# One slot constant of an attention loop: the transposition of the row maxima goes from place 0 to place 1

## The chip, the cores and the metric

The kernel runs on one core of a Trainium2 chip. The time is device microseconds of one launch; three runs of the kernel before are shown, and one execution was taken by the profiler. The engines are named as in the profile: PE (TensorE), DVE (VectorE), ACT (ScalarE), POOL (GpSimd), SP (SyncE, which here only starts DMAs).

## The reference

Two post-norm layers on x of 8 sequences x 256 tokens x 256 channels, float32. Only the first step of layer 0 is touched: causal attention with 16 heads of size 8 on the first 128 channels.

```python
q = einsum('bte,hde->bhtd', xs, wq); k = ...; v = ...
wei = einsum('bhtd,bhsd->bhts', q, k) * 8 ** -0.5
wei = softmax(where(causal, wei, -inf))
out = einsum('bhts,bhsd->bhtd', wei, v)
x = layernorm(x + pad(out))
```

After it come an expert-choice MLP with 16 experts, a gated scan over the tokens and a top-2 mixture of 8 experts with a shared one, each followed by a layer norm. They are as before.

## The kernel before, in words

`attention` works through the 8 sequences in a software pipeline of stages s = -2 to 7. A stage has 12 places (k = 0 to 11), and each engine has its own written-out order of them: one loop over s and k in the program of PE, one in ACT's, one in DVE's, one in POOL's. Nothing reorders at run time; an engine that meets a wait stops, and all behind it on that engine stops too. In stage s the sequences are at different steps:

- Sequence s: pass A. `scores_a(s, k)` (L698 to L717) makes a bank of scores on PE at every place, `maxima(s, k)` (L536) takes the row maxima of that bank on DVE (L543). There are two banks (abank), so PE can be at most two ahead of DVE.
- Sequence s+1: `qkv` on PE at places 1 and 2 (L787), `qkv_out` on ACT (copies L416 and L420), `qk_rest` (L568) at places 1 and 2 and `qk_parts` (L578 to L590) at places 2 and 5 on DVE. These split q and k into bfloat16 parts. `fill` transposes them on PE (L798), and `fill_out` copies them out on ACT (L446, kT) and DVE (L599, qT).
- Sequence s-1, after all 12 maxima: `neg_max` on DVE (L547 to L563, five small dependent instructions, the last is L559) turns the maxima into three bfloat16 parts `nm`. `nm_rows_T` on PE (L758 to L764) waits for them and transposes them into a PSUM bank, `nmT_out` on ACT (L399 to L402) copies that to SBUF, and SP, which waits for the copy (L265), starts two DMAs (L267) that put the rows beside qT. Then pass B, `scores_b` (L719 to L731, three banks), computes the scores less their row maxima, ACT takes the exponentials (`exps`, L429), POOL cuts off what lies above the diagonal (`cut`, L343 to L349), and `values` multiplies with v on PE.
- `LAG = 3`: `scores_b` of sequence s-1 begins at place 3 of stage s; at places 0, 1 and 2 it does the last three chunks (9, 10, 11) of sequence s-2.

The two orders around the change, shortened:

```python
# PE (L833 to L854), place k of stage s
scores_a(s, k)
if k == NMT_SLOT: nm_rows_T(s - 1)
if k in (1, 2): qkv(s + 1, k - 1)
...
scores_b(b, kb)      # k < 3: sequence s-2, chunk 9 + k; else s-1, chunk k-3
# ACT (L470 to L485)
if k == NMT_SLOT: nmT_out(s - 1)
if k in (1, 2): qkv_out(s + 1, k - 1)
...
exps(b, kb)
```

On DVE `neg_max` stands at place 0 ahead of `maxima(s, 0)` whatever NMT_SLOT is. On POOL the order within a stage is `scales(s-3)`, `cut(s-2, 1, 2, 6)` (which waits for the exponential of chunk 11), `cut(s-1, 0, 0, 2)` and so on. The transposition, QKV and the other users of the two banks `misc` keep one order among themselves (`free_bank`); the transposition comes first of a stage in it, ahead of `qkv`. Stage 1 is the first with a transposition; the one of the last sequence stands behind the loop (L860 on PE, L495 on ACT). In stage 2 POOL also does `bias_parts` (L331 to L341). Statistics of the layer norm come on DVE from stage 3 on.

Of the kernel before, what the change touches and what calls it, by code (L numbers as in the profile page):

```python
# [32 lines left out]
KS = SLOTS * HD  # L33
KM = KS + 3

NMT_SLOT = 0
STAT_SLOT = 0
REST_SLOTS = (1, 2)
NORM_SLOT = 2
# [82 lines left out]
def attention(nc, m, x_in, Wq, Wk, Wv, r0_w, r0_b, e0_w, e0_b, W1, b1, rms_w, r1_w, w_gate, w_up, w_down,  # L122
              sw_gate, sw_up, sw_down):

    with ExitStack() as ctx:
# [269 lines left out]
        def _(act):  # L395
# [3 lines left out]
            def nmT_out(b):  # L399
                act.wait_ge(nmT_ps, b + 1)  # L400
                at_least(act, nm_rows, 32 * b)
                act.copy(nmT[:, :], misc[NMT % 2][:, :].bitcast(BF16)[0:48, 0:T]).then_inc(nmT_sb, 1)  # L402
# [64 lines left out]
            for s in range(-2, NB):  # L467
                def has(n):
                    return uses(s)[n]
                for k in range(12):  # L470
                    if k == NMT_SLOT and has(NMT):
                        nmT_out(s - 1)
# [217 lines left out]
        def _(pe):  # L690
# [7 lines left out]
            def scores_a(b, k):  # L698

                n = 12 * b + k  # L700
                u, c, par, pairs = chunk(k)
                bank = abank[n % 2]
                if n == 0:
                    pe.wait_ge(q_zero, 2)
                if c == 0:

                    pe.wait_ge(k_sb, 4 * b + 2 * u + 2)
                    pe.wait_ge(q_sb, 8 * b + 4 * u + 4)
                at_least(pe, a_max, n - 1)
                w = P if c < 2 else T  # L710
                t = 0 if c < 2 else 1
                pe.matmul(bank[:, :].rearrange("p (h s) -> p h s", h=len(pairs))[:, :, w - P:w], ident_b[:, :],  # L712
                          causal[:, 0:len(pairs), :], start=True, stop=False, skip_group_check=True)
                for j, pair in enumerate(pairs):
                    mm = pe.matmul(bank[:, j * w:(j + 1) * w], qT[:, b % 2, par, pair, t * P:(t + 1) * P],  # L715
                                   kT[:, b % 2, pair, 0:w], start=False, stop=True, skip_group_check=True)
                mm.then_inc(a_ps, 1)  # L717
# [40 lines left out]
            def nm_rows_T(b):  # L758
                free_bank(b - ahead[NMT], NMT)
                pe.wait_ge(nm_tok, b + 1)  # L760
                for t in range(TT):
                    mm = pe.transpose(misc[NMT % 2][:, :].bitcast(BF16)[0:48, t * P:(t + 1) * P],
                                      nm[:, t, :, :, :].rearrange("p a i r -> p (a i r)"), ident_b[:, :])
                mm.then_inc(nmT_ps, 1)  # L764
# [65 lines left out]
            for s in range(-2, NB):  # L830
                def has(n):
                    return uses(s)[n]
                for k in range(12):  # L833
                    if 0 <= s < NB:
                        scores_a(s, k)
                    if k == NMT_SLOT and has(NMT):
                        nm_rows_T(s - 1)
# [821 lines left out]
```

## Time and profile before

| | |
|---|---|
| runs | 489.25, 485.38, 489.18 us; median 489.18 |
| profiled execution | 489.26 us, span 487.5 us |
| mean granted TensorE clock | 0.907 of full |
| busy, share of the span | PE 395.2 us (81%), DVE 372.6 (76%), ACT 207.0 (42%), POOL 168.8 (35%) |
| attention | from 0 to some 204 us; stages 1 to 7 from 40.5 to 174 us |

Times in the rows are microseconds from the span's start. A row of the timeline is start, duration, engine, line, operation, out<-in, shape, how many were merged, and in brackets how long the engine had been idle and what ended that. The starts of back-to-back DVE rows lie closer than their durations, since the durations include the pipeline's emptying.

### The profile page before, as it was taken

The page shows a single profiled execution, that of the slowest core. Times are in us where ns is not written, and L with a number is a line of the kernel's source. Part 1 is how long each engine was busy: PE and PEld are TensorE (multiplying, and loading weights), DVE is VectorE, ACT ScalarE, POOL GpSimd, SP SyncE. Part 2 cuts the span into 40 slices and gives each one's busy share as a digit, 9 for nine tenths or more (in the row PEclk, how much of TensorE's full clock was granted, in tenths as well). Part 3 has the DMA queues.
Part 4 walks back from the last instruction along what each step waited for, and adds up shares of the span by engine and source line. Part 5 has one row for each costly group of instructions (what it writes and reads, how often), then busy time and mean ns, then how long its engine had stood idle before and what let it go on. Part 6 is the DMA issues. An engine that isn't in the chain of part 4 may idle for free. (4 is left out here: it accounts for less than half of the span.)

```text
span 487.5 us, 8407 instructions
## 1 busy us (share of the span) xinstructions
PE 395.2 (81%) x2879; PEld 310.7 (64%) x2879; DVE 372.6 (76%) x1169; ACT 207.0 (42%) x444; POOL 168.8 (35%) x277
## 2 busy tenths in 40 slices
PE   3566788988978967667189487999999999999991
PEld 1344556656656734545067467888888888888881
DVE  1588889999999835488756977778879779778775
ACT  2214557666765757367034264242223333233221
POOL 8700314323332344187212322122234334334332
PEclk9989999999999989597559887599999999999997
DMA  6920000000000000000000000000001001001001
GB/s 203 280 75 3 2 3 4 1 3 4 1 5 1 3 3 1 1 1 2 0 0 0 2 0 0 1 1 2 0 2 44 0 1 44 1 0 45 2 1 43
DMA packets 10474, 9.61 MB, mean 20 GB/s; under 512 B 1984, under 2 KB 9408, under 8 KB 10432
## 3 DMA queue, kind: packets, MB, share of 16 engines
q1 hardware_dynamic: 10432, 9.08, 6.2%
q8 instruction: 23, 0.38, 0.3%
q14 instruction: 19, 0.16, 0.1%
HBM read 6.79 MB, written 2.10 MB: 18 GB/s over the span
## 5 line engine op out<-in xcount | busy, mean ns | idle before, releaser
L1132 POOL TENSOR_TENSOR act_lo<-act_in,act_hi 128x256 fp32r<-128x256 f32 x72 | 51.8, 741 | 101.9 <-ACT act_hi L1222 52.0
L543 DVE TENSOR_REDUCE mx<-abank 128x2 f32<-128x512 f32 (+1 forms) x96 | 65.4, 686 | 5.4 <-PE abank L715 3.6
L348 POOL TENSOR_SCALAR_AFFINE_SELECT probs<-probs 128x1024 f32<-128x1024 f32 x32 | 35.3, 1104 | 92.2 <-ACT probs L429 92.2
L429 ACT ACTIVATE probs<-bbank 128x512 f32<-128x512 f32 x96 | 56.6, 606 | 21.5 <-PE bbank L729 21.4
L1530 PE MATMUL mm<-hT_hi,w_hi 128*128 128x512 f32 x144 | 59.3, 412 | 0.0
L1530 PE MATMUL mm<-hT_lo,w_hi 128*128 128x512 f32 x144 | 58.5, 406 | 0.0
L1530 PE MATMUL mm<-hT_hi,w_lo 128*128 128x512 f32 x144 | 58.1, 404 | 0.0
L1458 DVE SCALAR_TENSOR_TENSOR x<-dn,w,x 128x256 f32<-128x256 f32 x128 | 53.1, 477 | 1.1 <-PE dn L1530 0.9
L1439 DVE SCALAR_TENSOR_TENSOR half<-half,mm 128x512 f32<-128x512 f32 x36 | 24.7, 686 | 29.9 <-ACT half L1226 29.8
L1222 ACT CAST act_hi<-act_in 128x512 fp32r<-128x512 f32 x36 | 22.3, 621 | 47.8 <-DVE act_in L1443 47.8
L712 PE MATMUL abank<-causal,ident_b 128*128 128x256 bf16 (+1 forms) x96 | 31.2, 325 | 14.1 <-DVE mx L543 7.9
L1530 PE MATMUL dn<-w_hi,act_hi 128*128 128x256 f32 x144 | 40.6, 282 | 0.9 <-POOL act_lo L1132 0.9
L1530 PE MATMUL dn<-w_lo,act_hi 128*128 128x256 f32 x144 | 40.4, 281 | 0.0
L1530 PE MATMUL dn<-w_hi,act_lo 128*128 128x256 f32 x144 | 40.3, 280 | 0.0
L729 PE MATMUL bbank<-qT,kT 128*128 128x128 bf16 (+1 forms) x256 | 36.6, 250 | 3.4 <-DMA qT<-nmT 3.4
L715 PE MATMUL abank<-kT,qT 128*128 128x128 bf16 (+1 forms) x256 | 39.0, 257 | 0.0
L1226 ACT ACTIVATE half<-mm 128x512 f32<-128x512 f32 x36 | 21.5, 598 | 40.2 <-PE mm L1530 39.9
L1530 PEld LDWEIGHTS mm<-hT_hi,w_lo 128*128 128x128 f32 x144 | 28.1, 195 | 7.0
L1530 PEld LDWEIGHTS mm<-hT_hi,w_hi 128*128 128x128 f32 x144 | 28.0, 195 | 5.3
L1530 PEld LDWEIGHTS mm<-hT_lo,w_hi 128*128 128x128 f32 x144 | 28.1, 195 | 5.1
L599 DVE COPY qT<-misc 64x512 bf16<-64x512 bf16 x64 | 26.8, 418 | 5.2 <-ACT kT L446 3.2
L1099 POOL TENSOR_TENSOR rstd<-mv,half_neg 128x4 f32<-128x4 f32 x12 | 12.4, 1034 | 48.2 <-DVE mv L1316 48.2
(238 smaller groups left out, 937.0 us busy)
## 6 DMA issues: line engine op xcount, KB each, us to landing
x<-in_L_attn_x SPq DMA_DIRECT2D x8, 256.0 KB, 4.5
out<-x SPq DMA_DIRECT2D x8, 256.0 KB, 2.3
w<-in_L_ffn_w_down SPq DMA_DIRECT2D x1, 1024.0 KB, 10.3
w_nat<-in_L_attn_W SPq DMA_DIRECT2D x1, 512.0 KB, 6.1
e0w<-in_L_ffn_expert_w SPq DMA_DIRECT2D x1, 256.0 KB, 5.1
qT<-nmT SPq DMA_DIRECT2D x16, 12.0 KB
e0b<-in_L_ffn_expert_b SPq DMA_DIRECT2D x1, 128.0 KB, 5.9
w<-in_L_ffn_sw_gate SPq DMA_DIRECT2D x1, 128.0 KB, 3.7
```

The costliest lines, as they stand in the source:

```text
L348: pool.affine_select(out=part, in_=part, compare_op=ALU.is_ge, fill=0.0, base=0, pattern=[[0, 8], [1, P]], channel_multiplier=-1).then_inc ...
L429: act.activation(probs[:, u, k % 6, :], bbank[n % 3][:, :], ACT.Exp, scale=SCALE).then_inc(b_exp, 1)
L543: dve.tensor_reduce(mx[:, t, par, pairs[0]:pairs[-1] + 1], abank[n % 2][:, :].rearrange("p (h s) -> p h s", h=len(pairs)), AX.X, ALU.max). ...
L599: dve.tensor_copy(qT[rows, b % 2, par, 2 * f:2 * f + 2, :], fill_view(b, f)[rows, 0]).then_inc(q_sb, 1)
L712: pe.matmul(bank[:, :].rearrange("p (h s) -> p h s", h=len(pairs))[:, :, w - P:w], ident_b[:, :], causal[:, 0:len(pairs), :], start=True, ...
L715: mm = pe.matmul(bank[:, j * w:(j + 1) * w], qT[:, b % 2, par, pair, t * P:(t + 1) * P], kT[:, b % 2, pair, 0:w], start=False, stop=True, ...
L729: mm = pe.matmul(bank[:, j * w:(j + 1) * w], kT[:, b % 2, pair, s0:s0 + P], qT[:, b % 2, par, pair, t0:T], start=True, stop=True)
L1132: pool.tensor_tensor(act_lo[:, i % 2, at].bitcast(F32R), act_in[:, i % 2, at], act_hi[:, i % 2, at], ALU.subtract).then_inc(lo_ok, 1)
L1222: act.copy(act_hi[:, j % 2, :].bitcast(F32R), act_in[:, j % 2, :]).then_inc(hi_ok, 1)
L1439: dve.scalar_tensor_tensor(h, h, 1.0, gb[:, :], ALU.add, ALU.mult).then_inc(mul_ok, 1)
L1458: dve.scalar_tensor_tensor(x[:, n, :], d, share, x[:, n, :], ALU.mult, ALU.add).then_inc(dn_add, 1)
L1530: w = pe.matmul(dst, a[u].bitcast(F32R), b[v].bitcast(F32R), start=first and n == 0, stop=last and n == 2)
```

## The change

`NMT_SLOT` goes from 0 to 1. On PE `nm_rows_T(s-1)` then stands after `scores_a(s, 0)`, `scores_b(s-2, 9)` and `scores_a(s, 1)` instead of after `scores_a(s, 0)` alone, and still ahead of `qkv(s+1, 0)`. On ACT `nmT_out(s-1)` stands after `exps(s-2, 9)` instead of ahead of it, and still ahead of `qkv_out(s+1, 0)`. This holds in stages 1 to 7. DVE's, POOL's and SP's orders, all instructions and all buffers stay as they are.

```diff
-NMT_SLOT = 0
+NMT_SLOT = 1
 STAT_SLOT = 0
```

## Rows read from the trace of the kernel before

**Rows 1.** Busy time by stretch: stage 4, columns named in its first line.
```profile
core 0: us, PE busy (x) PEld busy (x) DVE busy (x) ACT busy (x) POOL busy (x), PEclk, DMA share, GB/s
...
98.55:118.30 19.75, 17.28 (x200) 12.41 (x200) 18.83 (x61) 13.00 (x28) 6.18 (x8) 1.00 0.01 2
```
**Rows 2.** Waits of PE from 20 to 175: us, times, longest.
```profile
PE misc L762 <- DVE nm L559: 10.1, 8, 1.9
```
**Rows 3.** Instructions of line 581: ns, shortest, median and longest.
```profile
L581 DVE COPY stacks<-stacks x16: 180/186/1092, 14.1 to 148.1; 128x128 bf16<-128x128 bf16 x16
```
**Rows 4.** Timeline of PE, start of stage 4.
```profile
98.63 0.27 PE L762 MATMUL misc<-ident_b,nm 128*48 128x128 bf16 x2 [1.27 <-DVE nm L559]
98.84 0.39 PE L729 MATMUL bbank<-qT,kT 128*128 128x256 bf16 x2
...
99.51 0.86 PE L787 MATMUL misc<-wT,in_T 128*128 128x384 f32 x2
...
100.75 0.81 PE L787 MATMUL misc<-wT,in_T 128*128 128x384 f32 x2
...
102.39 0.39 PE L729 MATMUL bbank<-qT,kT 128*128 128x128 bf16 x4
```
**Rows 5.** Timeline of ACT, the same stretch.
```profile
98.94 0.36 ACT L402 COPY nmT<-misc 48x256 bf16<-48x256 bf16 x1 [1.64 <-PE misc L762]
...
100.57 0.38 ACT L420 CAST stacks<-misc 128x256 bf16<-128x256 f32 x1
...
101.76 0.38 ACT L420 CAST stacks<-misc 128x256 bf16<-128x256 f32 x1
102.03 0.62 ACT L429 ACTIVATE probs<-bbank 128x512 f32<-128x512 f32 x1
```
**Rows 6.** Timeline of DVE and POOL, the same stretch.
```profile
102.51 0.28 DVE L578 CAST rest_b<-rest 128x256 bf16<-128x256 f32 x1
102.71 0.22 DVE L579 COPY stacks<-stacks 128x256 bf16<-128x256 bf16 x1
102.85 1.08 DVE L581 COPY stacks<-stacks 128x128 bf16<-128x128 bf16 x1
103.84 0.18 DVE L582 COPY stacks<-stacks 128x128 bf16<-128x128 bf16 x1
...
104.49 0.28 DVE L590 TENSOR_TENSOR stacks<-rest,rest_b 128x128 bf16<-128x128 f32 x1
...
102.71 1.17 POOL L348 TENSOR_SCALAR_AFFINE_SELECT probs<-probs 128x1024 f32<-128x1024 f32 x1 [0.93 <-ACT probs L429]
105.63 1.09 POOL L348 TENSOR_SCALAR_AFFINE_SELECT probs<-probs 128x1024 f32<-128x1024 f32 x1 [1.75 <-ACT probs L429]
```
**Rows 7.** Timeline of PE and DVE, start of stage 1.
```profile
40.59 0.27 PE L762 MATMUL misc<-ident_b,nm 128*48 128x128 bf16 x2 [1.26 <-DVE nm L559]
...
41.24 0.86 PE L787 MATMUL misc<-wT,in_T 128*128 128x384 f32 x2
...
42.71 0.42 DVE L568 TENSOR_TENSOR rest<-misc,stacks 128x256 f32<-128x256 f32 x1 [0.58 <-ACT stacks L420]
```
**Rows 8.** Timeline of PE, DVE and POOL, start of stage 2.
```profile
58.56 0.27 PE L762 MATMUL misc<-ident_b,nm 128*48 128x128 bf16 x2 [1.86 <-DVE nm L559]
...
59.58 1.59 PE L787 MATMUL misc<-wT,in_T 128*128 128x384 f32 x2
...
57.66 0.71 POOL L341 TENSOR_TENSOR e0b_low<-e0b_rest,e0b_mid 128x256 bf16<-128x256 f32 x1
57.88 0.53 DVE L559 CAST nm<-nmr 128x32 bf16<-128x32 f32 x1
...
61.78 0.42 DVE L568 TENSOR_TENSOR rest<-misc,stacks 128x256 f32<-128x256 f32 x1 [1.27 <-ACT stacks L420]
...
63.77 0.42 DVE L568 TENSOR_TENSOR rest<-misc,stacks 128x256 f32<-128x256 f32 x1 [0.81 <-ACT stacks L420]
...
64.44 1.08 DVE L581 COPY stacks<-stacks 128x128 bf16<-128x128 bf16 x1
```
**Rows 9.** One microsecond of stage 2: length, PE busy, PEclk, DMA share, GB/s.
```profile
60.00:61.00 1.00, 1.00 (x3) 0.50 0.04 12
```

## The prediction, made before the changed kernel was run

> **What bounds the kernel now.** The chain that ended last reaches back only into the second layer; it says nothing of the stretch that changes. So I read the busy time by stage first. In stage 4, which is like stages 3, 5 and 6, DVE is busy for 18.83 of 19.75 us and PE for 17.28, at full clock [rows 1]. The 0.9 us that DVE lacks are the pauses between dependent small instructions: no wait of DVE for another engine is listed in that stage. DVE sets the period there. Next the waits of PE: it stands idle for the row maxima's parts eight times, 10.1 us in all [rows 2]. That looks like the prize, but where DVE is the bound PE's idle time is no price. So the timelines: what comes behind the transposition, and does any of it hold up DVE? Two things do.
>
> First, a collision in stages 2 to 6. Line 581, a copy within SBUF on DVE, takes 186 ns as a rule and 1092 at worst [rows 3]; of 16, five are the long ones, one in each of these stages. In stage 4 DVE starts it at 102.85, POOL's select has begun at 102.71 and runs to 103.88, and the next copy starts at 103.84 [rows 6]. DVE is stopped until POOL has ended. Second, true waits in stages 1 and 2: line 568 waits there for ACT's cast behind QKV, 0.58 us in stage 1 [rows 7] and 1.27 and 0.81 in stage 2 [rows 8]. These stages have no statistics yet, so DVE gets there early.
>
> **The change, part by part.** Nothing is added or removed. The transposition itself can't start sooner or later: DVE's order is the same, and DVE's last part is what the transposition waits for [rows 4]. What moves ahead of it on PE are chunk 9 of pass B and the second bank of pass A. They take from 98.84 to 99.51, 0.67 us [rows 4], and now fill part of the 1.27 us of idling. Their inputs are there: the bank was read by the last maximum, which DVE does before the parts. So QKV starts at 98.84 instead of 99.51, and all of PE and ACT behind it, down to the exponential of chunk 11, comes 0.67 us sooner.
>
> ACT's copy of the rows now stands behind the exponential of chunk 9. PE's idling begins at 98.63 - 1.27 = 97.36, its early chunk takes 0.39 [rows 4] and the exponential 0.62, as the one at 102.03 does; it ends at 98.4, before the copy's 98.94 [rows 5]. The copy keeps its time, and so do SP's wait and its two DMAs, which are the only ones moved; SP has nothing else queued. The rows had landed by 102.39, when PE used them without a wait [rows 4]. PE will get there up to 0.67 us earlier and may wait, at most until 102.39 again, so this costs nothing against before. Behind that wait stand pass A's place 4 and a fill; DVE needs both only after its next maximum.
>
> *Stages 3 to 6.* The exponential of chunk 11 comes at 101.36 instead of 102.03 [rows 5], and the select 0.67 sooner: 102.04 instead of 102.71, with the 1.09 us of an unhindered one until 103.13 [rows 6]. DVE is not earlier: it reaches line 578 at 102.51. Line 578 is a cast within SBUF, like line 559's in stage 2, which took 0.53 us beside POOL's line 341 [rows 8]; so I let the cast stop too. Before, 0.34 us of work (102.51 to 102.85) was done ahead of the stop; now it comes behind. The copy of line 582 starts at 103.13 - 0.04 + 0.34 = 103.43 instead of 103.84: 0.41 us a stage, four stages, **1.64 us**. Bounds: nothing, if the select is held up as much by something else, and 0.67 a stage (2.68) if the cast slips through. That line 568 gets its cast sooner is worth nothing here; the cover, DVE's own queue, is full.
>
> *Stage 1.* There is no chunk 9 of an earlier sequence yet; what moves is the second bank of pass A, 40.79 to 41.24. QKV starts 0.45 us sooner [rows 7], so does line 568, and 0.13 of its 0.58 us of waiting stays. **0.45 us**; between 0 and 0.58.
>
> *Stage 2.* PE idled 1.86 us there, and then its clock fell: QKV took 1.59 us instead of 0.86 [rows 4, 8], the granted clock was 0.50 [rows 9], that is 1.2 GHz. With 0.67 us of work put into the gap, 1.2 us of idling is left, as in stages whose clock stayed at 1.00 [rows 1, 4]. If it stays up here, the steady timeline applies from the transposition at 58.56 on. QKV at 58.76; from its start to the end of its cast takes 1.44 us (99.51 to 100.95) [rows 4, 5], so the first line 568 starts at 60.2 instead of 61.78. The second QKV comes 1.24 later, 60.00, and its cast ends 1.39 later (100.75 to 102.14), so the second line 568 starts at 61.42 instead of 63.77 [rows 8]: **2.35 us**. The select moves as much, so the collision of line 581 [rows 8] stays as it is. If the clock falls all the same, the gain is 0.8 (QKV at 58.76 instead of 59.58) to 1.2; I call it 1.0. I take the full clock, the nearest row being stage 4.
>
> *Stage 7 and the rest.* Stage 7 has no QKV and no such copies; I give it 0. The eighth transposition stands behind the loop and doesn't move. Everything after the attention waits for its end, so a gain is passed on whole.
>
> Sum: 0.45 + 2.35 + 1.64 = 4.44 us against the profiled 489.26: 484.8 us. The median of the runs is 489.18, so the same holds against it.
>
> **The rivals.**
>
> (a) The clock falls in stage 2 anyway and the collisions only change places: 0.45 + 1.0 = 1.45, 487.8 us. For it: the rows hold one gap with a fall behind it (1.86 us) and shorter ones without, and nothing tells where between them the fall begins; and DVE's long stop might simply begin earlier, at line 578, by as much as it ends earlier. Against it: the 0.34 us of copies that then stand behind the stop are far less than the 0.67 by which it ends sooner.
>
> (b) Nothing moves: what PE gains, DVE's queue swallows in every stage, 489.3 us. The DVE waits in stages 1 and 2 speak against it.
>
> (c) The whole PE wait is on the path: seven eighths of 10.1 us [rows 2], 8.8 us, 480.4 us. DVE's 18.83 of 19.75 us speak against it.
>
> (d) Slower. The next select, 105.63 in stage 4, moves up with ACT's chain too, to 104.96, while DVE's last part (line 590, from 104.49 to 104.77) moves only 0.41, to 104.08 until 104.36 [rows 6]. 0.6 us lie between. If ACT gains that much more than DVE, DVE is stopped a second time, up to 1.09 us in each of stages 2 to 6: 5 x 1.09 = 5.45 against 4.44, 490.3 us. It decides where that select starts before line 590 does, 104.08. The Trainium skill speaks for this danger: "SBUF — State Buffer", section "Who interferes with whom", has it that a VectorE instruction with two inputs in SBUF, as line 590, also contends with a GpSimd instruction that reads SBUF, and that the one issued first holds the pair of ports for its whole length. By that rule the stop would be whole and not partial. No row shows line 590 itself stopped.
>
> **How the numbers follow.** The forecast has 0.60, (a) 0.17, (b) 0.11, (c) 0.05, (d) 0.07. The predicted time is 484.8. The forecast's own range is 483.4 (the cast slips through: 1.04 us more; some for the clock elsewhere) to 486.2 (the clock falls). The range takes in (a) and (b), 483.0 to 489.4, and leaves out (c), (d) and some tails. About 1% (4.9 us) can be told from no change: faster than 484.3 is (c) and somewhat over two fifths of the forecast, 0.05 + 0.26 = 0.31; slower than 494.1 is a tail of (d), 0.03; the rest is 0.66. The three runs shown differ by 3.9 us among themselves, so the sign is surer than the side of the 1% line.
>
> **What would show it.** Right: in stages 3 to 6 the transposition still follows the last part of the maxima, with some 0.6 us of PE idling instead of 1.27; QKV right behind it; the select about 0.67 us after the last statistics sooner than now; the long DVE instruction is line 578 with about 0.8 us in place of line 581 with 1.08; the period is 19.3 us. In stage 2 no clock of 0.50 and line 568 without its long waits. Wrong: a period of 19.7 us still, a cast at line 578 of 0.28 us with the select beside it, a second stop at lines 586 to 590, or PE waiting for the DMA beyond 3.5 us after ACT's copy.

## The result and the profile after

The changed kernel takes 482.84 us (median of 7 runs, 481.58 to 483.10). The kernel before, run beside it, takes 486.55 (7 runs, 484.35 to 489.25). The ratio is 0.9919, with a 95% interval of 0.9896 to 0.9941: the change gains 3.7 us, 0.8%. Against the 489.2 on which the prediction was built, 484.8 had been a ratio of 0.991. The ratio was forecast; the level was not: 482.84 lies 0.16 below the low end of the range.

The transpositions (line 762) mark the attention's stages in either trace. The time from one to the next, in us, with the sum from the first to the eighth:

| | stage 1 | 2 | 3 | 4 | 5 | 6 | 7 | sum |
|---|---|---|---|---|---|---|---|---|
| before | 17.97 | 20.33 | 19.74 | 19.73 | 19.75 | 19.74 | 16.56 | 133.82 |
| after | 17.63 | 18.02 | 19.38 | 19.37 | 19.38 | 19.38 | 16.57 | 129.73 |
| gain | 0.34 | 2.31 | 0.36 | 0.36 | 0.37 | 0.36 | -0.01 | 4.09 |
| forecast | 0.45 | 2.35 | 0.41 | 0.41 | 0.41 | 0.41 | 0 | 4.44 |

First stage 4 of the kernel after, PE's timeline (start, length, and in brackets how long the engine waited before it, and for whom), for [rows 4]:

```profile
95.13 0.27 PE L762 MATMUL misc<-ident_b,nm 128*48 128x128 bf16 x2 [0.57 <-DVE nm L559]
95.33 0.91 PE L787 MATMUL misc<-wT,in_T 128*128 128x384 f32 x2
...
96.63 0.81 PE L787 MATMUL misc<-wT,in_T 128*128 128x384 f32 x2
...
98.79 0.40 PE L729 MATMUL bbank<-qT,kT 128*128 128x128 bf16 x4
```

PE waits 0.57 us for the row maxima's parts instead of 1.27, and QKV follows 0.20 behind the transposition's start instead of 0.88. Place 3 uses the rows that the DMAs bring without a wait, at 98.79. Next ACT, DVE and POOL of that stretch, for [rows 5, 6]:

```profile
95.44 0.37 ACT L402 COPY nmT<-misc 48x256 bf16<-48x256 bf16 x1 [0.72 <-PE misc L762]
...
97.90 0.62 ACT L429 ACTIVATE probs<-bbank 128x512 f32<-128x512 f32 x1
```
```profile
98.98 0.85 DVE L578 CAST rest_b<-rest 128x256 bf16<-128x256 f32 x1
99.75 0.21 DVE L579 COPY stacks<-stacks 128x256 bf16<-128x256 bf16 x1
99.89 0.18 DVE L581 COPY stacks<-stacks 128x128 bf16<-128x128 bf16 x1
99.99 0.18 DVE L582 COPY stacks<-stacks 128x128 bf16<-128x128 bf16 x1
...
100.63 0.28 DVE L590 TENSOR_TENSOR stacks<-rest,rest_b 128x128 bf16<-128x128 f32 x1
```
```profile
98.59 1.09 POOL L348 TENSOR_SCALAR_AFFINE_SELECT probs<-probs 128x1024 f32<-128x1024 f32 x1 [0.31 <-ACT probs L429]
101.51 1.09 POOL L348 TENSOR_SCALAR_AFFINE_SELECT probs<-probs 128x1024 f32<-128x1024 f32 x1 [1.82 <-ACT probs L429]
```

Count from the transposition. The select starts at 3.46 instead of 4.08 (0.62 sooner). DVE reaches line 578 at 3.85 instead of 3.88: no sooner. So the select now runs over line 578 and not over line 581: the cast takes 0.85 us and ends at 99.83, behind the select's 99.68; the copies then take their 0.2. Line 582 comes at 4.86 instead of 5.21. That 0.35 us is the stage's gain. The second select starts 0.60 us behind the end of line 590 (100.91).

Stage 2, PE and DVE, for [rows 8]:

```profile
57.73 0.27 PE L762 MATMUL misc<-ident_b,nm 128*48 128x128 bf16 x2 [1.20 <-DVE nm L559]
57.93 0.91 PE L787 MATMUL misc<-wT,in_T 128*128 128x384 f32 x2
```
```profile
59.45 0.42 DVE L568 TENSOR_TENSOR rest<-misc,stacks 128x256 f32<-128x256 f32 x1 [0.48 <-ACT stacks L420]
60.64 0.42 DVE L568 TENSOR_TENSOR rest<-misc,stacks 128x256 f32<-128x256 f32 x1 [0.17 <-ACT stacks L420]
...
61.32 1.08 DVE L581 COPY stacks<-stacks 128x128 bf16<-128x128 bf16 x1
```

PE's gap is 1.20 us instead of 1.86, QKV takes 0.91 instead of 1.59, and line 568's two waits are 0.48 and 0.17 instead of 1.27 and 0.81. Line 581 is stopped as before. The same microsecond of stage 2 as in [rows 9], and stage 4, for [rows 1] (length, busy us of PE, PEld, DVE, ACT and POOL with instructions, granted clock as a share of 2.4 GHz, DMA share, GB/s):

```profile
60.00:61.00 1.00, 1.00 (x14) 0.81 (x11) 0.83 (x3) 0.93 (x3) 0.00 (x0) 1.00 0.05 13
...
95.13:114.50 19.37, 17.61 (x200) 12.20 (x201) 18.47 (x62) 13.05 (x28) 6.11 (x8) 1.00 0.01 3
```

The granted clock there is 1.00 and not 0.50. In stage 4 DVE does 18.47 us of work in 19.37: it is still the bound, and what it lost is the 0.36 us of standing stopped (18.83 before).

The two profiled runs differ by 7.7 us, though (489.26 and 481.58, spans 487.5 and 479.8). The attention's stages have 4.09 of it, and the first transposition comes 0.49 sooner, which is not of the change: in the nine other traces with `NMT_SLOT` at 0 or 1 it lies anywhere from 39.77 to 40.77. The other 3.1 lie behind the attention, where the instructions are the same. Busy time by stretch finds them in layer 2's stretch before the last experts: first before, then after, then the kernel before once more from another execution ("again", below).

```profile
203.50:232.80 29.30, 22.23 (x102) 15.10 (x102) 24.40 (x132) 19.24 (x63) 21.86 (x30) 0.78 0.01 2
232.80:336.40 103.60, 78.58 (x372) 65.89 (x372) 79.78 (x272) 37.14 (x82) 24.36 (x36) 0.77 0.00 1
336.40:487.50 151.10, 141.29 (x804) 123.16 (x804) 114.36 (x276) 41.90 (x70) 52.21 (x74) 0.97 0.04 15
```
```profile
198.90:228.10 29.20, 22.36 (x100) 15.15 (x100) 24.30 (x131) 19.25 (x63) 21.76 (x30) 0.78 0.00 1
228.10:328.50 100.40, 74.09 (x372) 62.11 (x372) 79.45 (x271) 37.07 (x82) 24.62 (x36) 0.80 0.00 1
328.50:479.80 151.30, 141.44 (x806) 123.15 (x804) 114.56 (x277) 41.89 (x70) 52.25 (x74) 0.97 0.04 15
```
```profile
232.40:332.80 100.40, 74.31 (x370) 62.28 (x370) 79.24 (x272) 37.02 (x82) 24.17 (x35) 0.80 0.00 1
```

The stretches before and behind agree within 0.2 us. The middle one holds the same 372 matmuls in 103.60 us at a mean clock of 0.77, or in 100.40 at 0.80; DVE, ACT and POOL do the same work in both. An execution of the kernel before can have either. In the twelve traces of this study, whose code behind the attention is the same, it takes 309.2 to 313.1 us from the last transposition to the end; the one that the prediction was read from is the longest.

### The profile page after: what moved, and what is told of

Its sections match the earlier page's. It is cut to its first block and busy times, and to the rows that moved or that the text cites. A ratio compares the mean times of both kernels' runs of the same rounds, so it can differ in the third digit from the quotient of the medians.

```text
span 479.8 us, 8407 instructions
## 1 busy us (share of the span) xinstructions
PE 390.7 (81%) x2879; PEld 305.2 (64%) x2879; DVE 370.6 (77%) x1169; ACT 207.3 (43%) x444; POOL 168.8 (35%) x277
```

## The experiments

Three batches, each with runs of the kernel before beside it: medians 485.75 (11 runs), 486.47 (one run) and 486.84 (17 runs). Since the level wanders by 3 us with layer 2's clock, single runs are judged by their stages.

**The kernel before, unchanged ("again").** No edit.

> The kernel before, unchanged, profiled once more. Attention from the first transposition of the maxima to the last took 133.8 us in the profile before and 129.7 after the change; from the last transposition to the end 313.1 and 310.0. Theory (the 3.1 us of the later part is the TensorE clock's luck, not the change): attention 133.8 within 0.3, or some 2.3 shorter if the clock stays up in stage 2; the later part anywhere from 309 to 314, and off 313.1 by about half of the change in half-clock time between 235 and 335 us. Rival (the change itself shortens the later part): the later part 313.1 within 0.4 again.

485.71 us. Its stages are those of before to 0.01 us up to stage 6 (17.97, 20.33, 19.75, 19.74, 19.74, 19.74). Stage 7 took 16.99, 0.43 more, with a granted clock of 0.50 from 158.1 to 161.0, right behind its transposition; so the attention's sum is 134.26, outside the 0.3 that was expected. From the last transposition to the end it takes 309.2 us where the first profile of the same kernel took 313.1, and the changed kernel 310.0. So the 3.1 us behind the attention are not of the change.

**Only stage 2 changed.**
```diff
-                    if k == NMT_SLOT and has(NMT):
+                    if k == (1 if s == 2 else 0) and has(NMT):
```


> The transposition and its copy moved in stage 2 alone. Theory: DVE's waits and the clock are what stage 2 gains: 18.0 us instead of 20.3, the other stages as before (18.0 for stage 1, 19.7 for 3 to 6), attention 131.5. Rival (the PE wait itself is on the path): stage 2 gains the 0.66 us by which PE's wait shrinks, 19.7, attention 133.2.

485.17 us; stages 17.98, 18.04, 19.76, 19.74, 19.75, 19.74. Stage 2 alone gains its 2.29, and no other stage moves: stage 2's gain doesn't depend on the others.

**The select taken out of DVE's way, on the kernel before and on the kernel after.** One constant moves DVE's first group of copies (lines 578 to 590) behind the next maximum.
```diff
-PART_SLOTS = (2, 5)
+PART_SLOTS = (3, 5)
```


> The kernel before with the first split of q and k on DVE (lines 578 to 590) at place 3 instead of 2, behind a maximum that reads PSUM. Theory (DVE is the bound, and POOL's select stops its copies within SBUF): line 581 takes 0.19 us everywhere, stages 3 to 6 take 18.85 us instead of 19.74, stage 2 19.4 instead of 20.3, attention 129.3, though PE waits for the maxima as long as before. Rival (PE's wait is on the path): stages 3 to 6 stay at 19.7.

> The changed kernel with that split at place 3 as well. Theory: the stop of line 578 (0.85 us for 0.28) goes, so stages 3 to 6 take 18.8 us instead of 19.38, as without the change; the moved transposition is worth nothing there once there is no collision. Stage 2 17.1 instead of 18.0, attention 126.5, about 3 us less than the changed kernel, 480 us in all. Rival (PE's wait is on the path): stages 3 to 6 some 0.4 us shorter than in the kernel before with the split at place 3.

On the kernel after it held for stages 3 to 6: 479.95 us (6 runs, ratio 0.9876, 0.9848 to 0.9904), these stages at 18.80 to 18.82, 0.56 shorter again; stage 2 took 17.71 and not 17.1, so the attention 127.11 and not 126.5. On the kernel before it missed: 485.15 us, stages 3 to 6 at 19.40 to 19.42 and not 18.85, stage 2 at 20.01 and not 19.4. Stage 4 of either, the kernel before with the edit first:

```profile
101.69 1.09 POOL L348 TENSOR_SCALAR_AFFINE_SELECT probs<-probs 128x1024 f32<-128x1024 f32 x1 [0.92 <-ACT probs L429]
...
102.08 0.84 DVE L578 CAST rest_b<-rest 128x256 bf16<-128x256 f32 x1
```
```profile
98.31 1.09 POOL L348 TENSOR_SCALAR_AFFINE_SELECT probs<-probs 128x1024 f32<-128x1024 f32 x1 [0.30 <-ACT probs L429]
...
98.70 0.68 DVE L543 TENSOR_REDUCE mx<-abank 128x2 f32<-128x512 f32 x1
99.30 0.28 DVE L578 CAST rest_b<-rest 128x256 bf16<-128x256 f32 x1
```

The maximum put ahead takes 0.60 us of DVE's time, so line 578 comes 0.6 later. With the late select of the kernel before that only moves the stop from line 581 to line 578 (0.84), as the change itself did by bringing the select 0.62 forward. With both, the select (until 99.40) runs over a maximum that reads PSUM, which it doesn't hold up, and over no more than the first 0.10 us of the cast, which takes its 0.28. So the stop is the price in these stages. It was 1.08 - 0.19 = 0.89 us on line 581; the change gave 0.36 of it back and this edit 0.56 more, 0.92 in all. Only stage 2 keeps its stop there (line 578, 0.84).

The two kernels with the edit differ by 0.60 us a stage, which the rival would allow too, since the kernel before kept a stop. What rules the rival out is DVE's own time. In stage 4 the period less DVE's busy time is the same in all of them: 19.73 - 18.83 = 0.90 us before, 19.37 - 18.47 = 0.90 after, 19.40 - 18.49 = 0.91 and 18.82 - 17.91 = 0.91 with the edit, though PE waits 1.27, 0.57, 1.27 and 0.57 us for the maxima. PE's wait adds nothing to the period.

**The same group one place later still**, on the kernel after, to bring it under the second select on purpose: rival (d) made to happen.
```diff
-PART_SLOTS = (2, 5)
+PART_SLOTS = (4, 5)
```


> The changed kernel with the first split on DVE at place 4, after the second pair of copies from PSUM, so that it meets POOL's second select instead of the first. In the changed kernel with the split at place 3 the second select began at 101.22 in stage 4, where place 4's split would have come to its third or fourth copy. Theory (a select that starts ahead of a copy within SBUF stops it whole): a stop of 0.9 to 1.0 us among lines 581 to 588 in stages 3 to 6, which take 19.7 us instead of 18.81. Rival (place 3 was good only because the split came later): 18.8 again.

493.12 us, stages 3 to 6 at 22.55, 21.22, 21.56 and 23.20. The stop came, in stage 4:

```profile
105.68 1.09 POOL L348 TENSOR_SCALAR_AFFINE_SELECT probs<-probs 128x1024 f32<-128x1024 f32 x1 [1.83 <-ACT probs L429]
...
105.78 1.14 DVE L578 CAST rest_b<-rest 128x256 bf16<-128x256 f32 x1
```

The cast starts 0.10 us behind the select and ends 0.15 behind its end: it stood for nearly the whole select. The Trainium skill, "SBUF — State Buffer", section "Who interferes with whom", says of copies and casts that use the ports shared with GpSimd that the instruction issued first holds them for its whole length and the other blocks; the trace agrees, with 1.14 us here and 0.85 where the cast came 0.39 later. The size was missed: stages 3 to 6 are 1.8 to 3.8 us longer than in the kernel after, not 0.3. PE idles 1.84 to 1.88 us once in each of them, and a granted clock of 0.50 follows each time; the mean clock is 0.84 in stage 3 (below). How much of the loss is order and how much is clock was not taken apart.

```profile
78.20:100.00 21.80, 19.53 (x197) 14.41 (x196) 18.39 (x60) 12.74 (x27) 6.15 (x8) 0.84 0.01 3
```

What the Trainium skill says there of an instruction with two SBUF inputs, on which rival (d) leaned, has rows too. In stage 1 of this run line 590 began 0.09 us behind a select:

```profile
47.07 1.33 POOL L348 TENSOR_SCALAR_AFFINE_SELECT probs<-probs 128x1024 f32<-128x1024 f32 x1 [23.43 <-ACT probs L429]
47.16 0.29 DVE L590 TENSOR_TENSOR stacks<-rest,rest_b 128x128 bf16<-128x128 f32 x1
```

DVE was not stopped, and the select took 1.33 us instead of 1.09: it had started while line 589, DVE's subtraction ahead of it (46.96 to 47.24), was running. So (d)'s condition, a select that starts before line 590 does, doesn't by itself mean a stop. The other way round, POOL first, stands in stage 2 of the kernel before, on a small two-input instruction of the maxima's parts, which takes 0.19 us alone:

```profile
56.45 0.67 POOL L337 TENSOR_TENSOR e0b_rest<-e0b,e0b_hi 128x256 f32<-128x256 f32 x1
56.60 0.57 DVE L554 SCALAR_TENSOR_TENSOR nmr<-mx,nm 128x32 f32<-128x32 f32 x1
```

**Whose order it is.** PE's order alone, then ACT's alone: the condition is changed in one of the two loops.
```diff
-                    if k == NMT_SLOT and has(NMT):
+                    if k == 1 and has(NMT):
```


> The transposition moved on PE alone; ACT's copy stays ahead of the exponential of chunk 9. Theory (what counts is that PE issues chunk 9 and the second bank of pass A ahead of the wait): QKV and its casts come as early, the exponential of chunk 9 is late but nothing waits for it, stages 3 to 6 at 19.4 to 19.5, stage 2 at 18.0, attention 129.7 to 130.3. Rival (ACT's order is half of it): the exponential of chunk 9 pushes the cast and the exponentials back by up to 0.6 us, stages 3 to 6 at 19.7, attention 131 to 132.

> ACT's copy moved behind the exponential of chunk 9, the transposition left on PE where it was. The copy then waits for PE's chunk 9 and for its exponential, some 0.9 us, and so do the DMAs of the rows. Theory (DVE is the bound and has over 2 us of room for the rows): no more than 0.1 us a stage lost or won, attention 133.5 to 134.3, with a PE wait for the DMA of 0.5 to 1 us at place 3. Rival (a late row is on the path): 0.5 us or more lost in each of stages 2 to 6, attention 136 or more.

PE's alone: 483.04 us, stages 17.56, 18.03, 19.39, 19.36, 19.38, 19.37, sum 129.68: all of the change. ACT's alone: 488.77 us, stages 17.97, 20.33, 19.73 to 19.74: nothing up to stage 6, but stage 7 took 17.43 instead of 16.56, and the attention 134.66, above the 133.5 to 134.3 that were expected. With PE's alone, ACT does the copy first, and the exponential of chunk 9 waits behind it:

```profile
95.94 0.37 ACT L402 COPY nmT<-misc 48x256 bf16<-48x256 bf16 x1 [1.63 <-PE misc L762]
96.21 0.59 ACT L429 ACTIVATE probs<-bbank 128x512 f32<-128x512 f32 x1
...
96.95 0.38 ACT L420 CAST stacks<-misc 128x256 bf16<-128x256 f32 x1
```

The cast of the first QKV still starts 1.31 us behind the transposition (95.64), as it does in the kernel after (1.32); ACT has that much room. With ACT's alone the copy is late, and PE waits 0.50 for the DMA at place 3, in stage 4 at 102.76:

```profile
98.34 0.27 PE L762 MATMUL misc<-ident_b,nm 128*48 128x128 bf16 x2 [1.27 <-DVE nm L559]
...
102.76 0.40 PE L729 MATMUL bbank<-qT,kT 128*128 128x128 bf16 x4 [0.50 <-DMA qT<-nmT]
```

The stage is no longer for it: with DVE the bound, a half microsecond of PE's waiting costs nothing. In stage 7 it does cost. There DVE is busy for 13.75 us of 17.43, and PE reaches place 3 at 4.51 us behind the transposition (157.53) instead of 3.64 (157.85 in the kernel before); first this run, then the kernel before:

```profile
162.04 0.40 PE L729 MATMUL bbank<-qT,kT 128*128 128x128 bf16 x4 [0.82 <-DMA qT<-nmT]
```
```profile
161.49 0.40 PE L729 MATMUL bbank<-qT,kT 128*128 128x128 bf16 x4
```

The 0.87 us between them are the whole of stage 7's loss, at a granted clock of 1.00 in both. So the rival, a late row on the path, is right in stage 7 and wrong in stages 2 to 6. (From the last transposition to the end this run takes 312.1 us, one of the long ones, so its total is not compared.)

**Stage 2: the clock or the order?** POOL's five bias instructions stand ahead of stage 2's work, and three of them run beside DVE's maxima parts and stretch these. Moved behind the stage's second select (the first of sequence 1), on the kernel before, they shorten PE's gap and leave its order alone.
```diff
-                if s == 2:
-                    bias_parts()
...
+                    if s == 2:
+                        bias_parts()
```


> The kernel before with POOL's bias parts of stage 2 put after the first select of that stage, so that they no longer run beside DVE's parts of the maxima. Those parts then take 1.1 us instead of 2.1 and PE's gap ahead of the second transposition is 0.9 us instead of 1.86. It tells how much of the 2.3 us that stage 2 gained is the clock. Theory (the clock stays up, and that is about a third of it): stage 1 is 17.0 us instead of 18.0, stage 2 18.7 instead of 20.3 (2.3 less the 0.67 that PE's order is worth), no granted clock of 0.50 between 58 and 63 us. Rival (the clock costs nothing there, only the order counts): stage 2 stays at 20.2.

484.31 us. Each step of the parts took 0.18 or 0.19 us instead of up to 0.57, PE's gap was 0.89 us, and the clock stayed up (the two microseconds of the first QKV's end and the second QKV):

```profile
58.17 0.27 PE L762 MATMUL misc<-ident_b,nm 128*48 128x128 bf16 x2 [0.89 <-DVE nm L559]
59.04 0.86 PE L787 MATMUL misc<-wT,in_T 128*128 128x384 f32 x2
```
```profile
59.20:61.20 2.00, 2.00 (x13) 1.22 (x12) 1.38 (x3) 1.30 (x5) 0.00 (x0) 1.00 0.04 12
```

Stage 2 took 18.65, as expected. So of its 2.31 us, 20.33 - 18.65 = 1.68 are the clock, nearly three quarters and not the third that the expectation names, and 18.65 - 18.02 = 0.63 are PE's order. In stage 2 the half clock doesn't hang on the order: behind a gap of 1.86 us it came in each of four runs, behind 1.21 and less in none of eight, whichever order PE had. Stage 1 missed its expectation: 18.40 us and not 17.0, because a half clock fell into it instead (QKV took 1.32 and 1.49 us there):

```profile
39.77 0.27 PE L762 MATMUL misc<-ident_b,nm 128*48 128x128 bf16 x2 [1.26 <-DVE nm L559]
```
```profile
40.70:42.70 2.00, 2.00 (x6) 1.01 (x5) 0.96 (x3) 0.54 (x2) 0.00 (x0) 0.50 0.02 6
```

The same gap of 1.26 or 1.27 us stands ahead of this transposition in every run with the old order, without a half clock behind it in the other five; and a longer one, in stage 1 of the kernel before with the split at place 3, left the clock at 1.00:

```profile
48.22 0.38 PE L715 MATMUL abank<-kT,qT 128*128 128x128 bf16 x4 [2.05 <-DVE qT L599]
```

So the length of one gap doesn't settle it, and what else does is open.

**Everything together.** The kernel after, with the copies behind the next maximum and the bias instructions moved; then the same with the transposition one place further back.
```diff
-PART_SLOTS = (2, 5)
+PART_SLOTS = (3, 5)
...
+                    if s == 2:
+                        bias_parts()
```
```diff
-NMT_SLOT = 1
+NMT_SLOT = 2
```


> The transposition at place 1, the split at place 3 and POOL's bias parts after the first select of stage 2, together. Theory (three separate prices on DVE's path, two of them stops behind POOL): stage 1 16.6 us if the clock stays up, stage 2 17.7, stages 3 to 6 18.8, attention 126.1, a microsecond less than with the first two alone and some 7.5 less than before; ratio to the kernel before 0.985. Rival (the bias parts were hidden): attention 127.1, ratio 0.987 to 0.988 again.

> The same with the transposition at place 2, behind the first QKV, so that PE waits for the maxima hardly at all. Theory (DVE is the bound, PE's wait costs nothing once the copies don't collide): stages 3 to 6 18.8 us as with place 1, stage 2 up to 0.6 us less, rows landing later with a PE wait for the DMA of about 1 us at place 3 that costs nothing; attention 125.5 to 126.2. Rival (PE's remaining wait of 0.57 us a stage is on the path): stages 3 to 6 18.3, attention 123.5.

The first: 479.26 us (6 runs), ratio 0.9851 (0.9822 to 0.9881), the fastest of the study; it is not told apart from the kernel without the bias move (0.9876). Stage 1 gained its 0.96 (17.57 to 16.61), stage 2 lost 0.60 of it (17.71 to 18.31), where 17.7 had been expected. Its trace shows why: the moved instructions now run over DVE's second group of copies.

```profile
65.76 0.40 POOL L339 CAST e0b_mid<-e0b_rest 128x256 bf16<-128x256 f32 x1
66.23 0.73 POOL L341 TENSOR_TENSOR e0b_low<-e0b_rest,e0b_mid 128x256 bf16<-128x256 f32 x1
```
```profile
65.88 0.42 DVE L578 CAST rest_b<-rest 128x256 bf16<-128x256 f32 x1
...
66.36 0.66 DVE L581 COPY stacks<-stacks 128x128 bf16<-128x128 bf16 x1
```

0.42 and 0.66 instead of 0.28 and 0.19: 0.61 us.

The second: 485.67 us (12 runs), ratio 0.9979 (0.9958 to 1.0001): the gain is gone. PE's wait for the maxima is gone too, up to the transposition behind the loop (1.0 us in all, 4.4 in the first), but a new one stands in its place, in stage 4:

```profile
97.61 0.29 PE L762 MATMUL misc<-ident_b,nm 128*48 128x128 bf16 x2
98.36 0.91 PE L787 MATMUL misc<-wT,in_T 128*128 128x384 f32 x2 [0.46 <-ACT nmT L402]
```

The second QKV needs the bank that ACT's copy reads, so it waits for that copy; the cast, the exponential and the select come later by as much, and the select meets line 578 again (0.74 us). Stages 3 to 6 take 19.28 instead of 18.81, and still end 0.90 us above DVE's busy time (18.38). That is 1.9 of the attention's loss. The largest part, 2.5 us, is in stage 7 (counted from DVE's line 550, 19.08 instead of 16.61): PE waits 1.17 us there for the DMA of the rows, and the granted clock is 0.50 from 158.6 to 162.0; the two were not taken apart.

## Why the prediction was right and where it failed

**The bound: right.** DVE sets the period in stages 3 to 6. PE's wait for the maxima fell by 0.70 us in each of them (1.27 to 0.57), the period by 0.36, which is what DVE's busy time fell by (18.83 to 18.47); with the transposition at place 2 the wait was gone and the period rose, again with DVE's busy time.

**Stage 2: right in size and mechanism.** 2.35 forecast, 2.31 measured; the clock stayed up, and moving the bias instructions alone, which shortens the gap in another way, kept it up too. (By the prediction's own terms the second line 568 would start at 60.00 + 1.39 = 61.39, not 61.42; that is 0.03 us.) That the clock would stay up behind 1.2 us of idling came true in every run, but two gaps of 1.26 and 1.27 us in other stages were followed by a half clock, so the nearest row was a weaker ground than it looked. Line 581 kept its stop, as said.

**Stages 3 to 6: right in mechanism, 1.45 us instead of 1.64.** The copies ahead of the stop went behind it, the cast took 0.85. The select came 0.62 sooner and not 0.67, which is the difference: QKV came 0.68 sooner but took 0.91 us instead of 0.86. That the stop is the price is shown by taking it away.

**Stage 1: 0.34 instead of 0.45, and by another way.** "0.13 of its 0.58 us of waiting stays" is wrong: 0.54 stays. QKV starts 0.36 sooner behind the transposition (0.29 instead of 0.65), and DVE reaches line 568 0.29 sooner as well, because the maximum ahead of it no longer waits for the second bank of pass A, which now comes ahead of the transposition. In the kernel before that maximum waited and was listed there:

```profile
41.44 0.69 DVE L543 TENSOR_REDUCE mx<-abank 128x4 f32<-128x512 f32 x1 [0.21 <-PE abank L715]
```

**ACT, SP and the DMAs: right at nothing for this change.** ACT's order alone moved no stage up to the sixth. It cost 0.87 us in stage 7, where DVE is not the bound; with PE's order changed as well the copy is not late, and stage 7 stays at 16.57.

**The rivals.** (a), the clock falling all the same, did not happen. (b) and (c) are refuted by the stages. (d) did not happen by a margin of 0.60 us, the figure that the prediction had. That a second stop is real, the copies moved under the second select showed; its condition, a select that starts before line 590 does, is not enough, as stage 1 of that run showed.

**The step that failed is the last one:** "Sum: 0.45 + 2.35 + 1.64 = 4.44 us against the profiled 489.26: 484.8 us. The median of the runs is 489.18, so the same holds against it." The difference was good to 0.35 us in the attention, but it was taken from a level that the kernel does not have. Two of the three runs shown were among the four longest of 36; seven have their median at 486.55, eleven others at 485.75, seventeen at 486.84. 486.55 - 4.44 = 482.1 would have been within 0.8 of the result. The profiled execution carries about 3 us of extra half clock in layer 2 (103.60 against 100.40 us), as the second profile of the same kernel showed. The prediction noted the spread of 3.9 us but used it for the chances; the range's low end, 483.0, is the same level less the change's own bounds (484.8 less 1.04 for a cast that slips through) and some 0.8 more. That the one trace and two of three runs were long ones was bad luck; that the level was taken as known was the error. What decides whether layer 2 takes 103.6 or 100.4 us stays open: the kernel before shows either in two executions, and no run here changes it on purpose.

## What to carry to other kernels

Where three runs spread by 0.8%, the change's difference and the kernel's level are two forecasts: give the range the spread of the level on both sides. Where an engine is the bound, price another engine's wait by what it lets start later, here which of DVE's instructions a POOL instruction runs over, and not by its length; taking that collision away was worth more (0.56 us a stage) than the wait that pointed to it (0.36). An operation moved back by one place can give, and by two take it all back: look for who next uses the buffer that it holds. What costs nothing in stages where one engine is the bound can cost in full in a stage where it isn't: the late rows cost nothing up to stage 6 and 0.87 us in stage 7.

## What the hardware showed

- A DVE cast or copy within SBUF that is issued while POOL's select of 1.09 us runs ended 0.04 to 0.18 us behind it, whenever it began: 1.14 us when it began 0.10 in, 0.85 when 0.39 in. Beside POOL's subtraction and cast, which are shorter, the same copy and cast took 0.66 and 0.42. Reductions that read PSUM took their 0.68 beside the same select.
- A DVE instruction with two SBUF inputs took 0.57 us instead of 0.19 when it began 0.15 behind POOL's subtraction of 0.67. Where a select began 0.11 us into such an instruction of DVE, DVE's took their usual 0.28 and 0.29, and the select took 1.33 instead of 1.09.
- In stage 2 the half clock of PE came behind each of four idle gaps of 1.86 us and behind none of eight of 1.21 us or less. The gap's length alone doesn't decide it: gaps of 1.26 and 1.27 us were followed by a half clock once each in stages 1 and 7 and in most runs not, and one of 2.05 us in stage 1 was not.
- One kernel's executions differed by up to 5 us (484.41 to 489.44 in one batch). Between two of them that were profiled, one stretch of 372 matmuls makes up 3.2 us: 103.60 us at a mean granted clock of 0.77, or 100.40 at 0.80.
